# First layer's feed-forward: two dense masked experts against tokens sorted into 33 tiles

## The chip, the cores and the metric

One program on one core of a Trainium2 chip. The metric is device time of one execution in microseconds. TensorE does matrix products and transposes, VectorE and ScalarE elementwise work, GpSimd elementwise work and indirect transfers, SyncE (SP) issues the plain transfers.

## What is computed

Two transformer layers on x of 4 x 1024 tokens by 256, all in float32. Each layer is `x = x + ga * attention(norm(x) * (1 + ca) + sa)`, then `x = x + gb * ffn(norm(x) * (1 + cb) + sb)`; the six vectors per batch entry come from a small product of a condition with `wmod`. In layer 0 attention is a linear one: with sigma = elu + 1 of q and k (64 wide), a causal cumulative sum of k v, and a retrieval from a fixed memory, mixed and projected by `w_o`. The feed-forward of layer 0:

```python
top1 = jnp.argmax(softmax(xf @ gate_w.T), axis=-1)              # two routed experts
one_hot = jax.nn.one_hot(top1, N_ROUTING, dtype=xf.dtype)
masked = xf[None, :, :] * one_hot.T[:, :, None]
h = jax.nn.relu(jnp.einsum('end,edh->enh', masked, w1) + b1[:, None, :])
expert_out = jnp.einsum('enh,ehd->end', h, w2) + b2[:, None, :]
routing_output = expert_out.sum(axis=0)
shared = jax.nn.relu(xf @ sw1 + sb1) @ sw2 + sb2                # every token
return (routing_output + shared).reshape(B, S, D)
```

The hidden width is 1024. A token's row is masked to zero for the expert that it did not choose, but that expert's `relu(b1) @ w2` and both `b2` are still added. Layer 1 is a windowed attention and a mixture of 16 experts with 2 per token, 640 places per expert and a shared expert; the change leaves it as it is except for its first steps.

## The kernel before, in words

Every engine has its own program, in fixed order, and they meet by semaphores. Float32 products that matter are done as three products of a high and a low float32r part (`product3`, lines 406 to 410): high x high, high x low, low x high.

`setup` loads small tensors and `wmod`, transposes and gates. `layer0` goes over 8 chunks of 4 x 128 = 512 tokens (`turn`, a loop in registers for chunks 1 to 6). In a turn TensorE walks through 24 steps (3 experts of 8 blocks of 128 hidden units). Step i is `up(c, i)`, 6 products of 512 columns into a bank of Y, and `down(c, i - 2)`, another 6 with the weights as stationary side. ScalarE applies bias and relu (line 572) and casts the high part (575), VectorE takes the low part (693). Expert 0 is the shared one; for the other two GpSimd multiplies the input by a mask (lines 515 and 522). Between the steps stand the attention and the inputs of the next chunk: `attn_in`, `attn_qkv`, `attn_scores`, `attn_values`, `attn_turn`, `attn_out`, `inputs_in` and `gate`, and `result` of the chunk before: ScalarE scales Y (581), TensorE transposes it (839), VectorE adds it to x (697). x stays in SBUF. SP loads the weights and zeroes `expert_rows` in DRAM (504).

`layer1_attention` then works on 8 chunks with its own turns; its first operations are the norm of chunks 0 and 1, read from x. `shared_and_routing` and `experts` follow; they are the same in both kernels.

## Time and profile before

| what | value |
|---|---|
| median of 3 runs | 1584.42 us (1578.51 to 1585.75) |
| span of the profiled execution | 1584.9 us |
| TensorE busy | 1362.8 us (86%) |
| VectorE, ScalarE, GpSimd busy | 895.3, 702.2, 507.1 us |
| chunk loop of layer 0 | 99.0 to about 788 us |
| first norm of layer 1 | 794.42 us |
| start of the last stage (experts) | about 1226 us |

The span runs from the first to the last instruction of one profiled execution; it and the runs agree. Busy time counts instructions in work, and for TensorE each product's full latency, overlapped ones once. What bounds a stage is read from the stage's own stretch, not from the shares of the whole.

### The profile page before, as it was taken

How to read it: one execution, taken by the hardware profiler on the slowest of the kernel's cores; microseconds unless marked ns; L12 is line 12 of the kernel's file. 1: busy time of each engine (PE TensorE's matmuls, PEld its weight loads, DVE VectorE, ACT ScalarE, POOL GpSimd, SP SyncE). 2: the span in 40 equal slices, each digit the busy share in tenths (PEclk: the TensorE clock that was granted, in tenths of full speed). 3: DMA queues.
4: the chain of work that ended last, by engine and by line, in shares of the span. 5: the costliest groups of instructions: out<-in, count | busy, mean ns of one | idle time of the engine just before them, and what ended most of it. 6: DMA issues, size and time to landing. Idle time of an engine off the chain costs nothing. (4 is left out here: it accounts for less than half of the span.)

```text
span 1584.9 us, 21263 instructions
## 1 busy us (share of the span) xinstructions
PE 1362.8 (86%) x7153; PEld 1137.7 (72%) x7153; DVE 895.3 (56%) x1766; ACT 702.2 (44%) x1261; POOL 507.1 (32%) x334
## 2 busy tenths in 40 slices
PE   4669999999999999999948888775898888888886
PEld 3447777777777777777737776664687888888885
DVE  2233534434443534343265889875654888888883
ACT  1344545545354545444424434432343554555551
POOL 0531111102011111102010324221375377777775
PEclk9579999999999999999968889886999899999998
DMA  2399500000000000000020000004355244344342
GB/s 67 140 205 129 54 0 1 0 0 0 0 0 0 0 0 0 0 0 1 1 91 1 14 14 22 17 27 134 110 192 173 72 109 119 96 106 103 98 78 25
DMA packets 89924, 87.25 MB, mean 55 GB/s; under 512 B 9111, under 2 KB 86017, under 8 KB 89876
## 3 DMA queue, kind: packets, MB, share of 16 engines
q1 hardware_dynamic: 74224, 71.40, 18.6%
q0 software_dynamic: 14592, 14.90, 4.8%
q8 instruction: 27, 0.44, 0.1%
q10 hardware_dynamic: 1060, 0.34, 0.1%
q14 instruction: 21, 0.17, 0.0%
HBM read 48.58 MB, written 37.90 MB: 55 GB/s over the span
## 5 line engine op out<-in xcount | busy, mean ns | idle before, releaser
L693 DVE TENSOR_TENSOR f_hidl<-f_hid,f_hidh 128x512 fp32r<-128x512 f32 x192 | 144.5, 756 | 348.9 <-ACT f_hidh L575 348.9
L572 ACT ACTIVATE f_hid<-Y,b 128x512 f32<-128x512 f32 x192 | 132.9, 692 | 305.8 <-PE Y L410 304.9
L408 PE MATMUL X<-expert_hin,ew_h 128*128 128x320 f32 (+1 forms) x384 | 126.8, 330 | 44.6 <-DVE expert_hin L1531 35.3
L408 PE MATMUL Y<-f_hidh,w2h 128*128 128x512 f32 x384 | 153.0, 398 | 11.8 <-ACT f_y L581 11.8
L409 PE MATMUL Y<-f_hidl,w2h 128*128 128x512 f32 x384 | 152.2, 396 | 0.0
L410 PE MATMUL Y<-f_hidh,w2l 128*128 128x512 f32 x384 | 152.0, 396 | 0.0
L1927 POOL DMA_INDIRECT out<-expert_out,ew_idx x80 | 130.3, 1628 | 31.2 <-issue 19.5
L409 PE MATMUL X<-expert_hin,ew_h 128*128 128x320 f32 (+1 forms) x384 | 123.8, 322 | 0.0
L410 PE MATMUL X<-expert_hin,ew_l 128*128 128x320 f32 (+1 forms) x384 | 123.6, 322 | 0.0
L575 ACT CAST f_hidh<-f_hid 128x512 fp32r<-128x512 f32 x192 | 119.1, 620 | 8.6
L408 PE MATMUL Y<-f_hS,w1h 128*128 128x512 f32 x256 | 108.3, 423 | 3.9 <-DVE f_hS L689 3.9
L408 PEld LDWEIGHTS X<-expert_hin,ew_h 128*128 128x128 f32 (+1 forms) x384 | 73.8, 192 | 49.2 <-issue 42.9
L2022 DVE SCALAR_TENSOR_TENSOR ew_gains<-gbrow,ew_weight,ew_gains 128x256 f32<-128x256 f32 x240 | 105.2, 499 | 1.8 <-ACT ew_gains L1982 1.3
L409 PE MATMUL Y<-f_hS,w1h 128*128 128x512 f32 x256 | 102.2, 399 | 0.0
L410 PE MATMUL Y<-f_hS,w1l 128*128 128x512 f32 x256 | 102.0, 399 | 0.0
L408 PEld LDWEIGHTS Y<-f_hidh,w2h 128*128 128x128 f32 x384 | 72.8, 190 | 32.2 <-issue 14.7
L522 POOL TENSOR_TENSOR f_hS<-f_hS,f_masks 128x1024 fp32r<-128x1024 f32 x16 | 37.6, 2375 | 160.1 <-PE Y L410 160.1
L386 POOL TENSOR_TENSOR lnf_y<-lnf_vareps,mhalf 128x4 f32<-128x4 f32 x8 | 10.8, 1353 | 242.8 <-DVE lnf_vareps L362 242.8
L409 PEld LDWEIGHTS Y<-f_hidl,w2h 128*128 128x128 f32 x384 | 72.6, 189 | 17.5
L410 PEld LDWEIGHTS Y<-f_hidh,w2l 128*128 128x128 f32 x384 | 72.3, 188 | 17.7
L1676 POOL DMA_INDIRECT expert_rows<-x,slot x64 | 66.5, 1039 | 55.8 <-issue 55.0
L1939 POOL TENSOR_TENSOR ew_l<-ew_raw,ew_h 128x1408 fp32r<-128x1408 f32 x15 | 58.4, 3894 | 70.6 <-ACT ew_h L1969 70.6
(348 smaller groups left out, 3398.6 us busy)
## 6 DMA issues: line engine op xcount, KB each, us to landing
expert_rows<-zeros SPq DMA_DIRECT2D x1, 10320.0 KB, 90.8
ew_rows<-expert_rows SPq DMA_DIRECT2D x16, 645.0 KB, 4.4
ew_raw<-in_L_ffn_w_gate SPq DMA_DIRECT2D x16, 352.0 KB, 4.8
ew_raw<-in_L_ffn_w_up SPq DMA_DIRECT2D x16, 352.0 KB, 5.9
x_residual<-c_x SPq DMA_DIRECT2D x8, 512.0 KB, 2.9
sw_rows<-x SPq DMA_DIRECT2D x8, 512.0 KB, 5.7
sw_stream<-x_residual SPq DMA_DIRECT2D x8, 512.0 KB, 5.2
ew_rawd<-in_L_ffn_w_down SPq DMA_DIRECT2D x16, 256.0 KB, 6.4
```

The costliest lines, as they stand in the source:

```text
L386: pool.tensor_tensor(ln.y[:], ln.ve[:], mhalf[:], ALU.pow).then_inc(done, 1)
L408: pe.matmul(out, wh, xh, start=start, stop=False)
L409: pe.matmul(out, wh, xl, start=False, stop=False)
L410: return pe.matmul(out, wl, xh, start=False, stop=stop)
L522: pool.tensor_tensor(hS[:, i], hS[:, i].bitcast(F32), masks[:, 1:2].to_broadcast([P, T2, TOK]), ALU.mult).then_inc(masked, 1)
L572: act.activation(hid[:, i % 2], Y[:, i % 2], ACT.Relu, bias=w["b1"][:, e, h:h + 1]).then_inc(fa, 1)
L575: act.copy(hidh[:, i % 3], hid[:, i % 2]).then_inc(fa, 1)
L693: v.tensor_tensor(hidl[:, i % 3], hid[:, i % 2], hidh[:, i % 3].bitcast(F32), ALU.subtract).then_inc(low, 1)
L1676: pool.indirect_dma_start(dram["rows"], bass.IndirectOffsetOnAxis(slot[:, kk, tt:tt + 1], 0), tiles[:, tt, :], None, bounds_check=SLOTS - ...
L1927: pool.indirect_dma_start(dram["out"], bass.IndirectOffsetOnAxis(idx[:, un.q, j:j + 1], 0), sw.out[:, un.q, j, :], None, compute_op=ALU.ad ...
L1939: pool.tensor_tensor(wgu[1][:, q], raw[:, q], wgu[0][:, q].bitcast(F32), ALU.subtract).then_inc(split, 1)
L2022: ins = v.scalar_tensor_tensor(out=g, in0=k["gbrow"][:, b, :], scalar=wt[:, un.q, b, j:j + 1], in1=g, op0=ALU.mult, op1=ALU.add)
```

## The change

`setup` and `layer0` become one block. The experts of layer 0 are split in two parts.

Part one goes over the 8 chunks, written out (turns -1 to 7). In turn c TensorE does the 8 steps of the shared expert of chunk c (`up`, `down`), and between them the attention of chunk c + 2 (`turn_a` to `values_a`) and the second half and the input of chunk c + 1 (`turn_b`, `out_b`, `h_b`, `rank_b`). The down product has the tokens as stationary side, so its result needs no transpose. Normalization goes to ScalarE; modulation of the input is by rows on VectorE. The gate is a row sum on VectorE; a running count (scan and a product with a triangle) gives every token a place, tokens of expert 0 from below, those of expert 1 from above, and GpSimd scatters the input rows to `ffn_rows` in DRAM.

Part two goes over 33 tiles of 128 rows of `ffn_rows`. Each tile belongs to one expert; `n0 <= i * P` compares a register, and the weights are addressed by it. Results go to `ffn_out`. `krow` is the constant row `b2 + b2 + sb2 + relu(b1) @ w2` of the expert not chosen. Layer 1 gathers the rows back, multiplies by the gate row and adds them to x, for chunks 0 and 1 on VectorE, for the others on GpSimd. `expert_rows` is zeroed in part two from ScalarE's queue. `gate` has three operations for four. The weights of the routed experts are loaded and split during turns 0 to 3.

```diff
+            def scatter(c):
+                pool.wait_ge(sv_slot, SL(c, "slot"))
+                for b in range(B):
+                    pool.indirect_dma_start(dram["ffn_rows"], bass.IndirectOffsetOnAxis(slots[:, c, b:b + 1], 0), hB[:, b, :], None,
+                                            bounds_check=S0 - 1, oob_is_err=False).then_inc(sent, 16)
...
+            def gate_b(c):
...
+                    ins = v.scalar_tensor_tensor(out=junk[:, b], in0=hB[:, b], scalar=1.0, in1=gwd[:], op0=ALU.mult, op1=ALU.mult, accum_out=g4[:, b:b + 1])
...
+                v.tensor_scalar(pick[:], g4[:], 0.0, None, ALU.is_gt).then_inc(bv, 1)
+                v.tensor_tensor_scan(cum[:, j + 1:j + 1 + B], keep4[:], pick[:], cum[:, j:j + 1], ALU.mult, ALU.add).then_inc(bv, 1)
...
+            def slot_b(c):
+                j = slice(B * c, B * c + B)
+                v.wait_ge(bt, BT(c, "rank"))
...
+                v.tensor_tensor(slotf[:], place[:, j], X[:, 3, RANK:RANK + B], ALU.subtract).then_inc(sv_slot, 1)
+                v.tensor_tensor(pick[:], pick[:], down_place[:, j], ALU.mult).then_inc(sv_slot, 1)
+                v.wait_ge(sv_slot, SL(c, "down"))
+                v.tensor_tensor(slots[:, c, :], slotf[:], pick[:], ALU.add).then_inc(sv_slot, 1)
...
             def up(c, i):
+                    pe.wait_ge(bv, BV(c, "lo1"))
...
-                    ins = product3(pe, Y[:, i % 2], w["w1h"][:, e, t_, cols], w["w1l"][:, e, t_, cols],
+                    ins = product3(pe, Y[:, i % 2], w1[:, t_, 0, cols], w1[:, t_, 1, cols], hS[:, 0, t_], hS[:, 1, t_], t_ == 0, t_ == T2 - 1)
...
             def down(c, i):
...
+                q = step(c, i) % 3
+                for b in range(B):
+                    o = Y[:, 2 + b // 2, (b % 2) * D:(b % 2 + 1) * D]
+                    pe.matmul(o, hidh[:, q, bs[b]], w2[:, i, 0], start=i == 0 and b % 2 == 0, stop=False)
+                    pe.matmul(o, hidh[:, q, bs[b]], w2[:, i, 1], start=False, stop=False)
+                    ins = pe.matmul(o, hidl[:, q, bs[b]], w2[:, i, 0], start=False, stop=i == HT0 - 1 and b % 2 == 1)
+                ins.then_inc(downs, 1)
...
+            for c in TURNS:
+                for i in range(HT0):
+                    if i < 2 and isF(c - 1):
+                        down(c - 1, HT0 - 2 + i)
+                    if i == 0 and isA(c + 2):
+                        turn_a(c + 2)
+                    if i == 1 and isB(c + 1):
+                        turn_b(c + 1)
+                    if i == 2 and isA(c + 2):
+                        qk_a(c + 2)
+                    if i == 3 and isB(c + 1):
+                        out_b(c + 1)
+                    if i == 4 and isA(c + 2):
+                        v_a(c + 2)
+                    if i == 5 and isA(c + 2):
+                        scores_a(c + 2)
...
+                    if i == 6 and isB(c + 1):
+                        h_b(c + 1)
+                    if isF(c):
+                        up(c, i)
+                        if i >= 2:
+                            down(c, i - 2)
+                    if i == 7:
+                        if isA(c + 2):
+                            values_a(c + 2)
+                        if isB(c + 1):
+                            rank_b(c + 1)
+                    if c == NC - 2 and i == 5:
+                        pe.wait_ge(low_w, NW)
+                        pe.wait_ge(ba, BA(NC - 1, "combT"))
+                        for o in range(2):
+                            for h in range(HT0):
+                                for j in range(2):
+                                    ins = pe.matmul(X[:, 2, o * D:(o + 1) * D], rb1[:, o, h:h + 1].to_broadcast([P, P]), rw2[:, o, h, j].bitcast(F32),
+                                                    start=h == 0 and j == 0, stop=h == HT0 - 1 and j == 1)
+                        ins.then_inc(krow_pe, 1)
...
+            def rows_in_(i):
+                pe.wait_ge(rows_in[i % 4], 16 * (i // 4 + 1))
+                reach(pe, pv_in, i)
...
+                    ins = pe.transpose(X[:, 3, t_ * P:(t_ + 1) * P], hr[:, i % 4, t_ * P:(t_ + 1) * P], ident[:])
...
+            def up2(i, e):
+                pe.wait_ge(pv_in, i + 1)
+                reach(pe, pv_v, i - 1)
...
+                q = i % 2
+                for t_ in range(T2):
+                    for j, hl in ((0, 0), (0, 1), (1, 0)):
+                        for g in range(2):
+                            ins = pe.matmul(Y[:, 2 * q + g], hsT[:, q, j, t_], rw1[:, bass.ds(e, 1), t_, hl, g * TOK:(g + 1) * TOK].rearrange("p o n -> p (o n)"),
+                                            start=t_ == 0 and j == 0 and hl == 0, stop=t_ == T2 - 1 and j == 1)
+                ins.then_inc(pt_up, 1)
+
+            def turn2(i):
+                pe.wait_ge(pv_v, i + 1)
+                reach(pe, pv_h, 2 * i)
+                for h in range(HT0):
+                    ins = pe.transpose(X[:, h // 4, (h % 4) * P:(h % 4 + 1) * P], V2[:, h * P:(h + 1) * P], ident[:])
+                ins.then_inc(pt_h, 1)
+
+            def down2(i, e):
+                reach(pe, pv_y, PY(i - 1, "out"))
+                if i == 0:
+                    pe.wait_ge(krow_v, KV(0, "row1"))
+                for h in range(HT0):
+                    if h % 4 == 0:
+                        pe.wait_ge(pv_h, 2 * i + h // 4 + 1)
+                    pe.matmul(X[:, 2], hid2[:, 0, h], rw2[:, bass.ds(e, 1), h].rearrange("p o i n -> p (o i n)"), start=h == 0, stop=False)
+                    ins = pe.matmul(X[:, 2, D:2 * D], hid2[:, 1, h], rw2[:, bass.ds(e, 1), h, 0].rearrange("p o n -> p (o n)"), start=False, stop=h == HT0 - 1)
+                ins.then_inc(pt_down, 1)
+
+            rows_in_(0)
+            down(NC - 1, HT0 - 2)
+            rows_in_(1)
...
+            n0 = pe.value_load(n0u[0:1, 0:1], min_val=0, max_val=B * S)
+            last = None
+            for i in range(NTILE):
+                e = n0 <= i * P
+                up2(i, e)
+                if i:
+                    down2(i - 1, last)
+                turn2(i)
+                if i + 2 < NTILE:
+                    rows_in_(i + 2)
+                last = e
+            down2(NTILE - 1, last)
...
+            def hid_high(i):
+                act.wait_ge(pt_h, i + 1)
+                for g in range(2):
+                    act.activation(hid2[:, 0, 4 * g:4 * g + 4].rearrange("p h n -> p (h n)"), X[:, g], ACT.Relu).then_inc(pa_h, 1)
...
+            for i in range(NTILE):
+                if i == 4:
+                    act.wait_ge(endv, EV(0, "zero"))
+                    act.dma_start(dram["rows"].rearrange("(p q) (i r) -> p (q i) r", p=P, i=2),
+                                  zeros.unsqueeze(1).to_broadcast([P, 2 * SLOTS // P, ROW // 2])).then_inc(zero_out, 16)
...
+            def bias(i, e):
+                v.wait_ge(pt_up, i + 1)
+                reach(v, pt_h, i)
...
+                v.tensor_tensor(V2, Y[:, 2 * (i % 2):2 * (i % 2) + 2].rearrange("p a n -> p (a n)"),
+                                b1rows[:, bass.ds(e, 1), :].rearrange("p o n -> p (o n)"), ALU.add).then_inc(pv_v, 1)
...
+            def hid_low(i):
+                for g in range(2):
+                    v.wait_ge(pa_h, 2 * i + g + 1)
+                    v.scalar_tensor_tensor(out=hid2[:, 1, 4 * g:4 * g + 4].rearrange("p h n -> p (h n)"), in0=X[:, g], scalar=0.0,
+                                           in1=hid2[:, 0, 4 * g:4 * g + 4].rearrange("p h n -> p (h n)").bitcast(F32),
+                                           op0=ALU.max, op1=ALU.subtract).then_inc(pv_h, 1)
...
+            def out(i, e):
+                v.wait_ge(pt_down, i + 1)
+                reach(v, stored[i % 2], 16 * (i // 2))
+                v.tensor_tensor(y2[:, i % 2], X[:, 2, 0:D], krow[:, bass.ds(e, 1), :].rearrange("p o n -> p (o n)"), ALU.add).then_inc(pv_y, 1)
+                v.wait_ge(pv_y, PY(i, "row"))
+                v.tensor_tensor(y2[:, i % 2], y2[:, i % 2], X[:, 2, D:2 * D], ALU.add).then_inc(pv_y, 1)
...
+            def gather(c):
+                for b in range(B):
+                    pool.indirect_dma_start(G[:, c % 2, b, :], None, dram["ffn_out"], bass.IndirectOffsetOnAxis(slots[:, c, b:b + 1], 0),
+                                            bounds_check=S0 - 1, oob_is_err=False).then_inc(g_in[c % 2], 16)
+
+            def ffn_add(c):
+                pool.wait_ge(g_in[c % 2], 16 * B * (c // 2 + 1))
+                pool.tensor_tensor(G[:, c % 2], G[:, c % 2], gbrow0[:], ALU.mult).then_inc(g_p, 1)
+                pool.wait_ge(g_p, GA(c - 2, "gated"))
+                pool.tensor_tensor(x[:, :, c, 0:D], x[:, :, c, 0:D], G[:, c % 2], ALU.add).then_inc(g_p, 1)
+                pool.wait_ge(g_p, GA(c - 2, "x"))
+
+            gather(0)
+            gather(1)
             norm(0)
+            pool.wait_ge(g_v, GA(0, "x"))
+            gather(2)
             norm(1)
+            pool.wait_ge(g_v, GA(1, "x"))
+            gather(3)
```

## Rows read from the trace of the kernel before

**Rows 1.** The page: busy time of TensorE, share of the span, instructions.
```profile
PE 1362.8 (86%) x7153; PEld 1137.7 (72%) x7153; DVE 895.3 (56%) x1766; ACT 702.2 (44%) x1261; POOL 507.1 (32%) x334
```

**Rows 2.** The table by stretches, one chunk of layer 0.
```profile
core 0: us, PE busy (x) PEld busy (x) DVE busy (x) ACT busy (x) POOL busy (x), PEclk, DMA share, GB/s
...
366.00:455.00 89.00, 87.31 (x397) 67.68 (x396) 37.31 (x76) 43.41 (x78) 11.66 (x6) 0.98 0.00 0
```

**Rows 3.** Order of time, GpSimd: start, duration, line, operation.
```profile
361.35 4.55 POOL L515 TENSOR_TENSOR f_hE<-f_hS,f_masks 128x1024 fp32r<-128x1024 f32 x2 [17.92 <-DVE f_hS L689]
...
450.38 4.55 POOL L515 TENSOR_TENSOR f_hE<-f_hS,f_masks 128x1024 fp32r<-128x1024 f32 x2 [17.92 <-DVE f_hS L689]
```

**Rows 4.** The page, costliest groups: columns as the page's key says.
```profile
L408 PE MATMUL Y<-f_hidh,w2h 128*128 128x512 f32 x384 | 153.0, 398 | 11.8 <-ACT f_y L581 11.8
```

**Rows 5.** Order of time, TensorE: chunk loop of layer 0, an expert of layer 1.
```profile
401.72 0.40 PE L409 MATMUL Y<-f_hidl,w2h 128*128 128x512 f32 x1
401.95 0.39 PE L410 MATMUL Y<-f_hidh,w2l 128*128 128x512 f32 x1
...
1256.98 0.28 PE L410 MATMUL Y<-ew_dh,expert_actl 128*128 128x256 f32 x1
1257.10 0.28 PE L408 MATMUL Y<-ew_dh,expert_acth 96*128 96x256 f32 x1
```

**Rows 6.** Order of time, TensorE: what lies between the products in that chunk.
```profile
370.75 1.04 PE L839 MATMUL X<-ident,f_y 128*128 128x128 f32 x8
...
383.79 3.65 PE L749 MATMUL X<-a_hT,wqkT 128*64 128x512 f32 x8
...
425.25 1.99 PE L789 MATMUL X<-wog,a_combT 64*128 64x256 f32 x8
...
442.15 1.88 PE L800 MATMUL X<-f_h,gwd 128*128 128x512 f32 x4
```

**Rows 7.** A group of the page and one line: VectorE, 512 and 1024 wide.
```profile
L693 DVE TENSOR_TENSOR f_hidl<-f_hid,f_hidh 128x512 fp32r<-128x512 f32 x192 | 144.5, 756 | 348.9 <-ACT f_hidh L575 348.9
...
L666 DVE TENSOR_TENSOR x<-x,X x8: 1221/1222/1223, 76.6 to 692.9; 128x1024 f32 x6, 128x1024 f32<-128x1024 f32 x2
```

**Rows 8.** The start: row groups and q/k at the slow clock; first product.
```profile
25.15 6.08 PE L319 MATMUL Y<-wm,scb 128*64 128x256 f32 x16
...
49.56 5.82 PE L749 MATMUL X<-a_hT,wqkT 128*64 128x512 f32 x8 [2.99 <-ACT a_hT L401]
...
806.91 4.32 PE L319 MATMUL Y<-wm,scb 128*128 128x256 f32 x16
...
L408 PE MATMUL Y<-f_hS,w1h x256: 393/394/795, 99.0 to 783.0; 128*128 128x512 f32 x128
```

**Rows 9.** Instructions of one line: count, ns min/median/max, first and last start.
```profile
L824 PEldq ALU_OP  x132: 32/32/32, 184.9 to 709.5; - x132
...
L408 PEld LDWEIGHTS Y<-f_hS,w1h x256: 186/188/330, 99.0 to 782.7; 128*128 128x128 f32 x128
```

**Rows 10.** The zeroing transfer, and the border to layer 1.
```profile
L504 SPq DMA_DIRECT2D expert_rows<-zeros x1: 2575/2575/2575, 86.7 to 86.7; - x1
...
expert_rows<-zeros SPq DMA_DIRECT2D x1, 10320.0 KB, 90.8
...
788.08 2.90 ACT L581 ACTIVATE f_y<-Y,gbb,mod 128x128 f32<-128x128 f32 x8 [2.81 <-PE Y L410]
...
794.42 1.40 DVE L355 BATCH_NORM_STATS2 ln1a_stats<-x 128x6 f32<-128x256 f32 x4 [0.33 <-PEq L417]
```

**Rows 11.** Indirect transfers of today; GpSimd at the second turn of layer 1.
```profile
L1676 POOL DMA_INDIRECT expert_rows<-x,slot x64 | 66.5, 1039 | 55.8 <-issue 55.0
...
828.04 2.35 POOL L1009 TENSOR_TENSOR x<-x,bog 128x1024 f32<-128x1024 f32 x1 [2.36 <-DVE xn L379]
...
853.00 1.02 POOL L386 TENSOR_TENSOR ln1a_y<-ln1a_vareps,mhalf 128x4 f32<-128x4 f32 x1 [22.62 <-DVE ln1a_vareps L362]
...
889.25 1.02 POOL L386 TENSOR_TENSOR ln1f_y<-ln1f_vareps,mhalf 128x4 f32<-128x4 f32 x1
```

More of the change, by code:

```diff
@@ L297 @@
-SMALL_LOADS = 15
-VROWS = 50
+S0 = (NT + 1) * P
+NTILE = NT + 1
+VROWS = 40
+SMALL_LOADS = 13
+LN_VEC0 = "stats aggr eps sq sqv half rstd nb".split()
 def x_of(a):
@@ L454, in layer0 @@
[L454 to L462 removed]
+        work = t("f_parts", [P, 6 * TOK], F32R)
@@ L477, in step, with raw @@
-        def step(c, i):
-            return STEP(c, "0") + i
-        def pipeline(eng, start, turn, end):
-            start()
-            turn(0, True, False)
-            with eng.Fori(1, NC - 1) as c:
-                turn(c, True, True)
-            turn(NC - 1, False, True)
-            end()
+        def raw(i):
+            r = raw01[:, i] if i < 2 else stag[:, i % 2]
+            return r.rearrange("p (h n) -> p h n", n=D) if parts[i][3] else r
+        sems = lambda *names: (sem(n, s) for n in names)
@@ new lines, in layer0 @@
+        BV = Steps(["x"] + LN_VEC0 + "hm h gate pick scan pickb priorb lo0 lo1".split())
+        SL = Steps("slotf down slot")
+        BP, BA, BT = Steps(LN_POOL), Steps("combT xn hi0 hi1"), Steps("combT out hT0 hT1 rank")
+        junk, zrow, trif = tmp, memn[:].rearrange("p b d -> p (b d)"), memn[:].rearrange("p b d -> p (b d)")[:, 0:P]
+        causalf = memn[:].rearrange("p b d -> p (b d)")[:, P:2 * P]
+        zeros = zrow[:, 0:ROW // 2]
+        zero_out = sem("zeros_stored", s)
+        sent, zsent = sems("scattered", "zeros_scattered")
@@ L604, in turn @@
-            def turn(c, ahead, behind):
-                for i in range(NSTEP):
-                    hidden(c, i)
-                    if behind and i == 1:
-                        result(c - 1)
-                    if ahead and i == 4:
-                        attn_h(c + 1)
-                    if ahead and i == 6:
-                        attn_sigma(c + 1)
-                    if ahead and i == 14:
-                        attn_comb(c + 1)
-                    if ahead and i == 19:
-                        inputs(c + 1)
@@ new lines, in _ @@
+            h_a(0)
+            split(0)
+            sigma_a(0)
+            v_a(0)
+            xn_a(1)
+            split(1)
+            act.wait_ge(st, ST(0, "cb"))
+            act.add(cbrow[:].rearrange("p b d -> p (b d)"), Y[:, 0:2].rearrange("p a n -> p (a n)"), 1.0).then_inc(sa, 1)
+            split(2)
+            act.wait_ge(st, ST(0, "sb"))
+            act.copy(sbrow[:].rearrange("p b d -> p (b d)"), Y[:, 2:4].rearrange("p a n -> p (a n)")).then_inc(sa, 1)
+            split(3)
+            act.wait_ge(st, ST(0, "gb"))
@@ new lines, in newton_b, with mod_b @@
+            def newton_b(c):
+                norm_newton(v, lnb, bv, BV, c, bp, BP(c, "pow"))
+                v.scalar_tensor_tensor(out=lnb.nb[:], in0=lnb.mv[:, :, 0], scalar=-1.0, in1=lnb.y[:], op0=ALU.mult, op1=ALU.mult).then_inc(bv, 1)
+            def mod_b(c):
+                v.wait_ge(ba, BA(c, "xn"))
+                v.wait_ge(sa, SA(0, "sb"))
+                v.tensor_tensor(hB[:], hB[:], cbrow[:], ALU.mult).then_inc(bv, 1)
+                v.wait_ge(bv, BV(c, "hm"))
+                v.tensor_tensor(hB[:], hB[:], sbrow[:], ALU.add).then_inc(bv, 1)
@@ L734, in _ @@
+            in_low(0)
+            in_low(1)
+            result(NC - 1)
+            v.wait_ge(krow_v, KV(0, "row1"))
+            last = None
+            for i in range(NTILE):
+                e = n0 <= i * P
+                bias(i, e)
+                if i:
+                    out(i - 1, last)
+                hid_low(i)
+                if i + 2 < NTILE:
+                    in_low(i + 2)
+                last = e
+            out(NTILE - 1, last)
         @block.tensor
         def _(pe):
-            bs = [slice(b * P, (b + 1) * P) for b in range(B)]
@@ L1027, in turn @@
                     bias(c)
+                if isinstance(c, int) and c <= 2:
+                    for j in ((3, 4), (5, 6), (7,))[c]:
+                        ffn_add(j)
+                        if j + 2 < NC:
+                            gather(j + 2)
                 if d:
```

1117 lines of the change are left out of this document (637 added, 480 removed).

## Prediction, made before the changed kernel was run

> **What bounds the kernel now.** I read the page first: TensorE is busy for 1362.8 of 1584.9 us (86%), the next engine 56% [rows 1]. The chain of waits places nearly all of its pieces behind 1226 us, in the last stage; the change doesn't touch that stage, so I left the chain. Next the table by stretches: the loop over the eight chunks of layer 0 runs from 99 to 788 us, one chunk takes 89.0 us (two starts of `mask` on GpSimd, 361.35 and 450.38), and in it TensorE is busy 87.31 of 89.00 at a granted clock of 0.98, so nearly always 2.4 GHz, VectorE 37.31 and ScalarE 43.41 [rows 2, 3]. So this loop is bound by TensorE's work, not by a wait: the one large wait of that engine in it is 11.8 us in all, for `f_y` at seven chunk borders [rows 4]. There a 512-column product starts every 0.2333 us (401.72 to 401.95, and so on without a gap), and a 256-column one with a new stationary block every 0.12 us (1256.98 to 1257.10) [rows 5]. A busy sum in the table of groups counts each product's whole latency (398 ns) and would overstate this, so all prices below are distances between starts.
>
> **Removed: one of three units of products.** Each chunk now has 3 x 8 steps of 12 products: 288 x 0.2333 = 67.2 us. The other 21.8 us of its 89.0 are attention, transposes, the gate product and the wait. Afterwards a chunk's turn has only the shared expert: 48 up products of 512 columns (11.2) and, since the down product now has tokens as stationary side and `w2` moving, 96 of 256 columns (11.5), together 22.7 us. Of the 21.8, these go: the transposes of `f_y` (1.04), the gate product (1.88, now a VectorE row sum) and half of the q/k product (3.65 / 2, as q and k share one 128-column block) [rows 6], and the wait of 11.8 / 7 = 1.7 for the ScalarE result. That leaves 15.4, and a turn of 38.1 us. The rank product adds about 0.1; with a small loss at the input transposes below I take 38.4.
>
> **Can the others keep 38 us?** VectorE per turn: four 1024-wide operations (1.22), thirteen 512-wide (0.76 in the mean), six 256-wide (0.42), two norms of about 2.8, four gate sums of 0.5, a dozen small ones of 0.17, and 1.2 waiting for the pow: 4.9 + 9.9 + 2.5 + 5.6 + 2.0 + 2.0 + 1.2 = 28 us [rows 7]; the norm's first part is the row at 794.42 [rows 10]. ScalarE has 24 pairs of activation (0.69) and cast in its 43.41 us and will have eight, so some 23. GpSimd: four scatters at 1.04 plus 0.3 each (5.4), a 2.4 us add, two pows, and in four turns two splits of 2.35. None fills the turn, but they are strictly in order. The longest chain is out_b, add (1.2), norm (2.0), pow (1.2), correction (0.9), normalize on ScalarE (1.4), `cbrow` and `sbrow` (2.4), then the transposes at step 6: about 15 us from the start of out_b at step 3, where TensorE has about 14 us of steps and inserts to lay beside it. So it is late by about 1 us, which I priced (38.4); the splitting of the next `hS` waits for up(c, 7) but lies beside one down step and the values products of the turn (about 6 us). Turns 0 to 5 are full: 6 x 38.4 = 230. Turn 6 has no attention but 32 full-precision products for `krow`; L789's four such products of 256 columns took 1.99 us, so they take 16 us on TensorE, and the turn 44. Turn 7 takes 23. Sum 297 us, for 689 before (99 to 788).
>
> **The start.** At the cold clock, from before's rows: transposes of the small loads until 14, modulation columns (a third of 10.4) until 18, the normed chunk 21, gate rows 27 (6.1), q/k 30 (half of 5.8), v 32, the second row group 36 (4.3), scores and values 47 (about 8), two more row groups 56 [rows 8]. Turn -1 then has the chain above at the slow clock, to 79, the second chunk's values to 87 and the third's transposes to 88.5. So the first product moves from 99.0 to 88 us [rows 8]. If the clock rises early it is 75, if the chain stretches 99: these are the ends.
>
> **Added: 33 tiles.** On TensorE a tile has 12 up products and 8 down products of 512 columns (20 x 0.2333 = 4.67), 8 of 256 (0.96), and 8 + 2 transposes at 1.04 / 8 = 0.13 (1.3): 6.9 us. Beside it VectorE has the bias (1.22), two 512-wide differences (1.4), two output adds (0.8) and one input difference (0.4), 3.9 us; ScalarE 1.8. The loop is skewed by one tile: ScalarE and the first VectorE half after the turn take 1.4 us, both halves 2.1, and the next tile's up products of 2.8 lie beside them; the bias (1.2) lies beside the previous tile's down products (2.8). So TensorE bounds it, 33 x 6.9 = 228. The weights' address comes from a register: the trace has no product with such an operand, but it has 132 register operations of TensorE, 32 ns each, before its `down` steps (L824), where the distance between products doesn't change [rows 9]. Bounds: nothing, if two such operations per product hide; 0.19 us per product (the length of a weight load, rows 9) if a product whose address is being worked out no longer overlaps its load. The first is the nearer row, since these very operations hide in today's loop. Two operations are 0.064 us, hidden beside 0.2333; beside the 0.12 of the short products part may show, and I take 0.04: 8 x 0.04 x 33 = 11 us. The Trainium skill (TensorE: Matmul & The Clock Gate, "Wait — 56ns, not 53.3ns?") says that with hardware decode off the sequencer spends about 62 ns on a matmul, which would bound short ones; no run here shows which decoder is on. By it a short product would need an estimated 0.062 + 0.064 = 0.126 us, and the sum would be 2 us instead of 11.
>
> Around the tiles: the last chunk's result goes through VectorE (1.2) and GpSimd (2.4) before the first bias, 3 us exposed. The zeroing of `expert_rows` moves from SP to ScalarE at tile 4; its issue took 2.6 us and its 10.3 MB 90.8 us to land [rows 10], so one tile is late by 3 us, and the landing lies beside some 190 us of tiles that are left. With that cover gone it would cost up to 90.8 less the four tiles already asked for, 63 us. The row loads are asked for over two tiles (14 us) ahead and such a transfer takes about 4, so contention with the zeroes costs nothing up to tripled latency. The end: last split 2.1, down 2.8, output 0.8, store with landing 3.4, block border 1: 10 us. The tiles are 228 + 11 + 3 + 3 + 10 = 255 us, in the place of the 6.4 between 788.0 and 794.4 [rows 10].
>
> **Layer 1.** Its first norm started at 794.4 on a chunk in SBUF. Now each chunk's four gathers (priced as today's scatters, 1.04 + 0.3 each [rows 11]) come first: 5.3, landing 3.5, two 1024-wide VectorE operations 2.4: 11.3 us; chunk 1 adds 2.4. GpSimd does the chunks 2 to 7 (4.7 us of adds, 5.3 of gathers each). In turn 0 this is 20 us between its bias (828 to 830) and the next pow (853), 23 free, so hidden; in turn 2, route's pow directly follows the bias (889.25) and comes 4.7 late, of which I count 2.3 as the two shorter `gate`s give 1.4 back [rows 11]. Layer 1 is 16 us longer. If GpSimd's cover were gone in every turn, 30.
>
> **Sum.** 1584.9 - 794.4 + 88 + 297 + 255 + 16 = 1446.5, say 1447 us. The profiled execution (1584.9) and the median of the runs (1584.4) are the same within 0.5 us, so nothing is shifted.
>
> **Rivals.** (a) *Loads don't overlap*: a register-addressed product waits for its address before its weight load is pulled ahead, 28 x 0.19 = 5.3 us per tile, 33 x 5.3 = 175 instead of 11: 1611, slower than before. It decides from 0.16 us lost per product on. For it: no such product was ever in the trace, and a load lasts 188 ns. Against: register operations on the same sequencer cost nothing today. 5%. (b) *Sequencer bound*: the comparison of n0 with the tile's place, scaled and added, is worked out anew for each product, five operations, on top of the dispatch of load and product. That dispatch is at most the 0.13 of a transpose [rows 6]; with 0.1 it makes 28 x (0.1 + 5 x 0.032) + 1.3 = 8.6 us per tile instead of 7.25, 45 more: 1492. 13%. For it: `e` is an expression of a register and not a value; against: it may be kept after its first use. (c) *The in-order engines bound the turns*: VectorE waits for a pow or for GpSimd behind the scatters while the next `hidl` is due, and the splitting of `hS` isn't covered, 8 us per turn (the turn 46): 7 x 8 = 56 more, 1503. For it: the chain of 15 us beside 14, with eight changes of engine in it; against: VectorE has 10 us free. 14%. (d) *It doesn't do what it says*, tiles and loads serialise by the DMA or the code's fetch at 2 us a tile and more: 1515 and up, but below 1580. 3%. The forecast: 65%.
>
> **Range and chances.** Lower end: start at 75, no loss in the turns (6 x 37.1), tiles at 6.9 without extras: 1447 - 13 - 8 - 11 - 5 = 1410; I take 1405. The upper end takes in (b) and (c): 1510. Above lie (a) and (d), below little. Faster by over 0.5% (8 us, about what can be told from no change): 0.94; within it 0.01, a part of (d); slower 0.05, which is (a).
>
> **What would show it.** The distance from one turn's first up product to the next, 38.4 (46: rival c); VectorE waits on the pow of `lnb` and TensorE's on `b_h`. In the tile loop the distance between the same product of two tiles, 7.2 us; 8.6 with register operations in rows between products is (b), 12 with gaps before each product is (a). First product at 88, 33 tiles after about 385, layer 1 at 640, its later stages the same length as before; granted clock at the 2.4 GHz level through both loops. It is wrong if TensorE idles more than 2 us in a tile or the turns carry gaps of more than 3 us.

## The result, and the profile after

The changed kernel takes 1451.3 us (median of 4 runs, 1449.32 to 1457.5) where the kernel before takes 1585.1: ratio 0.916, 95% interval 0.913 to 0.920. Its profiled execution has a span of 1447.6 us; the forecast was 1446.5, rounded to 1447. The page of the changed kernel, busy time of the engines (for [rows 1]):

```profile
PE 1217.4 (84%) x7223; PEld 1076.9 (74%) x7224; DVE 937.5 (65%) x1928; ACT 566.6 (39%) x1059; POOL 553.8 (38%) x395
```

TensorE has 145 us less work, the span is 137 us shorter. Where the sum and the trace meet, in the sum's own order (times of the trace are starts of instructions):

| step | predicted | measured |
|---|---|---|
| first product of chunk 0 | 88 | 87.7 |
| turns 0 to 7, and 3 us before the tiles | 300 | 313.7 (87.7 to 401.4) |
| 33 tiles with register work and zeroing | 242 | 225.2 (401.4 to 626.6) |
| end of the tiles | 10 | 3.1 |
| layer 1 and later, against before | +16 | +27.4 |
| span | 1446.5 | 1447.6 |

Only the first and the last line are right; errors of +25 and -24 us cancel. The table by stretches for a turn with weight splitting (turn 2), turn 6 (with `krow`) and 150 us of tiles (for [rows 2]; columns as there). The first two are cut just before the values products at the end of a turn, so the second still holds those of turn 5; from first up product to first up product, turn 6 is 40.1 us (336.7 to 376.7):

```profile
core 0: us, PE busy (x) PEld busy (x) DVE busy (x) ACT busy (x) POOL busy (x), PEclk, DMA share, GB/s
163.20:204.30 41.10, 38.31 (x239) 33.24 (x239) 25.48 (x70) 22.35 (x42) 13.28 (x10) 0.96 0.12 39
328.50:374.60 46.10, 46.10 (x264) 40.75 (x263) 19.99 (x54) 13.96 (x24) 7.03 (x6) 0.96 0.07 21
450.00:600.00 150.00, 150.00 (x851) 129.57 (x850) 82.59 (x134) 29.74 (x66) 0.00 (x0) 1.00 0.62 95
```

In these 150 us of tiles TensorE never stops and keeps 2.4 GHz; in a turn it is idle for 2.8 of 41.1 us and below its full clock. The tiles in detail: products and register operations of one line, then the order of time (for [rows 5, 9]):

```profile
L1143 PE MATMUL Y<-rw,f_hS x396: 388/394/495, 401.4 to 618.0; 128*128 x192, 128*128 128x512 f32 x6
L1143 PEldq FUSED_REGOPS  x256: 46/46/99, 400.8 to 608.0; - x128
...
L1161 PEldq ALU_OP  x256: 32/32/39, 409.1 to 617.9; - x128
```

```profile
499.87 0.39 PE L1161 MATMUL X<-rw,f_parts 128*128 x1
500.10 0.28 PE L1162 MATMUL X<-rw,f_parts 128*128 x1
500.22 0.39 PE L1161 MATMUL X<-rw,f_parts 128*128 x1
500.45 0.28 PE L1162 MATMUL X<-rw,f_parts 128*128 x1
500.57 1.04 PE L1151 MATMUL X<-ident,f_gated 128*128 128x128 f32 x8
...
507.27 0.93 PE L1151 MATMUL X<-ident,f_gated 128*128 128x128 f32 x7
```

Register operations of 32 or 46 ns stand beside the products (a tile has 8 of each, for its 12 up and 16 down products), and a 512-column product still takes 0.23 us and a 256-column one 0.12 us to the next start. A tile is 6.70 us (500.57 to 507.27). The loop's 225.2 us are 33 of these, 221, and waits of 2.1 us in the first tile and 1.5 before the last down products.

The border to layer 1 (for [rows 10, 11]), GpSimd and then VectorE in order of time:

```profile
630.44 1.05 POOL L1313 DMA_INDIRECT gathered<-ffn_out,slots  x1 [225.52 <-POOLq L250]
...
634.40 1.00 POOL L1313 DMA_INDIRECT gathered<-ffn_out,slots  x1 [0.30 <-issue]
```

```profile
626.62 0.42 DVE L913 TENSOR_TENSOR f_hid<-X,a_exp 128x256 f32<-128x256 f32 x1 [2.63 <-PE X L1162]
...
640.88 1.23 DVE L1464 TENSOR_TENSOR gathered<-gathered,gbrow 128x1024 f32<-128x1024 f32 x1 [13.38 <-DMA gathered<-ffn_out,slots]
642.14 1.23 DVE L1466 TENSOR_TENSOR x<-x,gathered 128x1024 f32<-128x1024 f32 x1
643.40 1.40 DVE L184 BATCH_NORM_STATS2 ln1a_stats<-x 128x6 f32<-128x256 f32 x4
```

The four gathers are issued until 635.4, their rows are there at 640.9, and the first norm starts 16.8 us after the last product of the tiles.

### The profile page after: what moved, and what is told of

Same layout as the page of the kernel before. It is cut to its first block and busy times, and to the rows that moved or that the text cites. A ratio compares the mean times of both kernels' runs of the same rounds, so it can differ in the third digit from the quotient of the medians.

```text
span 1447.6 us, 21205 instructions
## 1 busy us (share of the span) xinstructions
PE 1217.4 (84%) x7223; PEld 1076.9 (74%) x7224; DVE 937.5 (65%) x1928; ACT 566.6 (39%) x1059; POOL 553.8 (38%) x395
## 5 line engine op out<-in xcount | busy, mean ns | idle before, releaser
L242 PE MATMUL X<-expert_hin,ew_h 128*128 128x320 f32 (+1 forms) x384 | 129.3, 337 | 42.7 <-DVE expert_hin L1875 33.7
L1313 POOL DMA_INDIRECT gathered<-ffn_out,slots x32 | 34.6, 1081 | 236.9 <-POOLq L250 225.5
L242 PEld LDWEIGHTS X<-expert_hin,ew_h 128*128 128x128 f32 (+1 forms) x384 | 75.8, 197 | 47.3 <-issue 38.5
L648 ACT ACTIVATE f_parts<-X 128x512 fp32r<-128x512 f32 x66 | 35.8, 595 | 178.5 <-PE X L1151 178.5
L797 DVE TENSOR_TENSOR f_parts<-f_hid,f_parts 128x512 fp32r<-128x512 f32 x64 | 49.5, 776 | 81.2 <-ACT f_parts L569 81.1
L1143 PE MATMUL Y<-rw,f_hS 128*128 (+1 forms) x396 | 100.5, 402 | 0.0
L1161 PE MATMUL X<-rw,f_parts 128*128 (+1 forms) x264 | 93.9, 393 | 1.5 <-DVE f_parts L906 1.5
L1143 PEld LDWEIGHTS Y<-rw,f_hS 128*128 128x128 f32 x396 | 71.9, 188 | 15.1
L566 ACT ACTIVATE f_hid<-Y,b 128x512 f32<-128x512 f32 x64 | 44.3, 692 | 83.9 <-PE Y L244 83.9
L243 PEld LDWEIGHTS X<-expert_hin,ew_h 128*128 128x128 f32 (+1 forms) x384 | 75.9, 198 | 0.0
L244 PEld LDWEIGHTS X<-expert_hin,ew_l 128*128 128x128 f32 (+1 forms) x384 | 75.3, 196 | 0.0
L1050 PE MATMUL Y<-sw,f_parts 128*128 128x256 f32 x256 | 75.1, 293 | 0.0
L1051 PE MATMUL Y<-sw,f_parts 128*128 128x256 f32 x256 | 74.4, 291 | 0.0
L1052 PE MATMUL Y<-sw,f_parts 128*128 128x256 f32 x256 | 74.1, 289 | 0.0
L1162 PE MATMUL X<-rw,f_parts 128*128 (+1 forms) x264 | 73.8, 280 | 0.0
```

The lines of the kernel that those rows point to most:

```text
L242: pe.matmul(out, wh, xh, start=start, stop=False)
L243: pe.matmul(out, wh, xl, start=False, stop=False)
L244: return pe.matmul(out, wl, xh, start=False, stop=stop)
L1050: pe.matmul(o, hidh[:, q, bs[b]], w2[:, i, 0], start=i == 0 and b % 2 == 0, stop=False)
L1051: pe.matmul(o, hidh[:, q, bs[b]], w2[:, i, 1], start=False, stop=False)
L1052: ins = pe.matmul(o, hidl[:, q, bs[b]], w2[:, i, 0], start=False, stop=i == HT0 - 1 and b % 2 == 1)
```

## Why a turn takes 41 us

TensorE's waits from 90 to 330 us, then VectorE and GpSimd around one of them, in turn 2 and in turn 4, and TensorE behind it:

```profile
PE X L1011 <- DVE b_h L747: 13.0, 6, 3.3
```

```profile
188.03 1.01 POOL L220 TENSOR_TENSOR lnb_y<-lnb_vareps,mhalf 128x4 f32<-128x4 f32 x1 [7.02 <-DVE lnb_vareps L736]
189.01 2.40 POOL L441 TENSOR_TENSOR rw<-staging,rw 128x1024 fp32r<-128x1024 f32 x1
189.07 2.35 DVE L197 TENSOR_TENSOR lnb_q<-lnb_y 128x4 f32<-128x4 f32 x1 [1.18 <-POOL lnb_y L220]
...
192.26 2.08 ACT L551 ACTIVATE b_h<-x,lnb_nb,lnb_y 128x256 f32<-128x256 f32 x4 [2.49 <-DVE lnb_nb L740]
196.91 1.97 PE L1011 MATMUL X<-ident,b_h 128*128 128x128 f32 x8 [2.79 <-DVE b_h L747]
...
276.13 0.17 DVE L197 TENSOR_TENSOR lnb_q<-lnb_y 128x4 f32<-128x4 f32 x1 [1.18 <-POOL lnb_y L220]
281.78 1.09 PE L1011 MATMUL X<-ident,b_h 128*128 128x128 f32 x8 [0.62 <-DVE b_h L747]
```

The first correction of the norm is an operation on 128x4 elements. In turn 4 it takes 0.17 us. In turn 2 it starts 0.06 us after GpSimd's split of a weight (L441) and takes 2.35 us, until that split ends. The splits are issued right behind the pow in turns 0 to 3, and in each of the four this operation takes 2.35 to 2.37 us and ends with the split. So of the 2.8 us that TensorE waits, 2.2 are VectorE standing behind GpSimd and 0.6 are the chain itself. The Trainium skill (SBUF — State Buffer, "SBUF: two separate sides") says that VectorE, in an operation with two SBUF inputs, and GpSimd, when it reads SBUF, hold their shared port pair for a whole instruction, and the later one waits. The trace agrees: 2.35 us in place of 0.17.

The wait has a second price. TensorE's clock behind it:

```profile
192.00:194.00 2.00, 2.00 (x15) 1.78 (x14) 1.73 (x5) 1.74 (x4) 0.00 (x0) 1.00 0.40 133
194.00:196.00 2.00, 0.12 (x2) 0.00 (x0) 1.59 (x2) 1.91 (x4) 0.00 (x0) 1.00 0.37 129
196.00:198.00 2.00, 1.09 (x5) 1.09 (x6) 2.00 (x5) 1.60 (x4) 0.00 (x0) 0.62 0.00 0
198.00:200.00 2.00, 2.00 (x9) 1.74 (x8) 1.44 (x10) 0.00 (x0) 0.00 (x0) 0.53 0.00 0
200.00:202.00 2.00, 2.00 (x16) 1.86 (x15) 0.00 (x0) 1.08 (x2) 0.00 (x0) 1.00 0.00 0
```

After 2.8 us of idleness it is granted 1.2 GHz for about 3 us, and the eight transposes take 1.97 us in place of 1.09. Such a fall follows each of the 32 waits of 2.8 to 3.9 us for `b_h` in turns 0 to 3 of the eight traces that have `h_b` at step 6, and none of the 16 waits of 0.6 to 1.0 us in their turns 4 and 5.

## The experiments

All medians are of 4 runs where nothing else is said, ratios are to the kernel before, with the 95% interval. Single executions of the changed kernel and its variants spread over 10 us and more, so differences under about 8 us are read from the traces. The runs were made on more than one chip, and the kernel before took 1582.7 to 1588.0 us beside them; the ratios take account of that, the differences to 1451.3 do not. Where a turn's length is given without its marks, it is from one turn's first up product to the next.

**Constant addresses.**

```diff
...
-                e = n0 <= i * P
+                e = int(i > NT // 2)
...
```

> The weights, the bias row and the constant row of each tile are addressed by a constant (tiles 0 to 16 the first expert, 17 to 32 the second) in place of the register; a tile that belongs to the other expert is computed with the wrong weights. Theory (register addressing is free, the loop runs at the product pitch): 1451 us, within 0.3% of the changed kernel, tiles still 6.7 to 6.8 us apart. Rival (part of each short product's register work shows, as my 0.04 us per product had it): up to 11 us less, 1440. Rival (a tile waits once for its comparison): 0.1 to 0.2 us per tile, 3 to 6 us less.

1448.3 us (1433.7 to 1461.4), ratio 0.912 (0.906 to 0.918). The tile loop has no register operation left and took 227.8 us against 225.2. Nothing was gained: register addressing is free here. The execution that was profiled was at the upper end for another reason, turns of 44 to 46 us: there the granted clock fell behind the values products of every turn 0 to 3 as well, in the trace above only in turn 3 and briefly in turn 2. Three more traces whose turns 1 to 3 are as in the changed kernel (short krow, eight tiles twice, early rows) have turns of 44.2 to 45.3 us too.

**h_b one step later.**

```diff
-                    if i == 6 and isB(c + 1):
+                    if i == 7 and isB(c + 1):
                         h_b(c + 1)
```

> TensorE transposes the next chunk's modulated input (h_b) one step later, at step 7 in place of 6, behind up(c, 6) and down(c, 4). Theory (the 2.8 us wait for b_h in each turn is only a matter of the place): the wait is covered by the 2.8 us of the step that now lies before it, while the splitting of hS has to wait for up(c, 7) anyway; seven turns x 2.8 us less = 20 us, less what turns up at the splitting: 15 to 19 us less, 1432 to 1436. Rival (the chain of engines bounds the turn): the wait moves to the next turn's first up product (waiting for the low part of hS) or to rank_b, and the time stays within 4 us of 1451.

1430.7 us (1425.9 to 1433.5), 0.904 (0.900 to 0.908): 20.6 us less than the change, a little more than the theory's 15 to 19. TensorE's waits in the same stretch of time:

```profile
PE X L1011 <- DVE b_h L747: 1.5, 2, 1.1
```

Two of its turns:

```profile
117.60:154.60 37.00, 37.00 (x241) 32.13 (x240) 25.84 (x71) 22.25 (x42) 13.82 (x10) 1.00 0.14 44
154.60:194.40 39.80, 39.80 (x239) 34.66 (x239) 25.48 (x70) 22.13 (x42) 13.30 (x10) 0.91 0.12 41
```

Same work, no idle time in either, 2.8 us apart: the second is longer by its clock alone, which fell here:

```profile
156.00:158.00 2.00, 2.00 (x11) 1.61 (x10) 0.79 (x1) 0.32 (x1) 0.59 (x1) 0.89 0.05 12
158.00:160.00 2.00, 2.00 (x8) 1.63 (x8) 0.00 (x0) 0.00 (x0) 0.00 (x0) 0.50 0.68 258
```

From 155.0 to 160.9 us TensorE is in `values_a`, 16 products of 65 columns in full precision (two rows of the trace each). The expectation of the next run calls them 24.

**Values in three parts.** `values_a` is cut into `memory_a`, `local_a` and `state_a`, put before `up(c, 7)`, between it and `down(c, 5)`, and behind; h_b at step 7.

```diff
...
+                    if spread:
+                        memory_a(c + 2)
                     if isF(c):
                         up(c, i)
+                        if spread:
+                            local_a(c + 2)
                         if i >= 2:
                             down(c, i - 2)
...
```

> The transposes h_b at step 7, as in the run before, and the 24 short full-precision products of values (65 columns), which stood together, in three parts before, between and behind the wide products of step 7. In the run with h_b late two turns took 37 and 38 us and the others 39.5 to 40.6; in those the granted clock went to 0.50 for 7 us from the middle of values on (157 to 164 us). Theory (that stretch of short products is what lets the clock fall): the clock stays at 1.00 in every turn, the turns take 37 us, 5 x 2.5 = 12 us less than with h_b late alone: 1418. Rival (the fall has another cause, or comes with every change of work): turns of 39 to 40 us as before, 1428 to 1432.

1420.7 us (1415.5 to 1422.4), 0.895 (0.891 to 0.900); the theory had 1418. One turn of it; its neighbours on both sides took 37.1 as well:

```profile
194.30:231.45 37.15, 37.15 (x240) 32.11 (x239) 25.68 (x71) 22.32 (x42) 13.77 (x10) 1.00 0.09 30
```

So the stretch of short products does lower the clock, in most turns though not in all: with h_b late alone it fell in the turns 1 to 5. With values in three parts it still fell in two turns, 0 and 4, for 3.4 us each (turns of 39.1 and 38.4 us), so the theory's "in every turn" did not hold.

**Values in three parts, h_b back at step 6.**

> Values in three parts, but h_b back at step 6. It separates the two causes of the lower clock. Theory (TensorE's idle wait for b_h in itself makes the clock fall behind it): each turn has the wait of 2.8 us and then some 3 to 4 us at 0.5, 4 to 4.5 us more than the 37 us of the turns without either; 6 x 4.2 = 25 us above the version with both edits, 1446. Rival (only the short products do it): the wait alone, 6 x 2.8 = 17 us more, 1437, and a clock of 1.00 behind the wait.

1437.2 us (1429.8 to 1441.1), 0.906 (0.902 to 0.910), the rival's number. But its trace shows the clock falling behind the wait, which the rival excluded:

```profile
240.00:242.00 2.00, 0.50 (x3) 0.50 (x4) 1.97 (x4) 2.00 (x5) 0.00 (x0) 0.72 0.01 4
242.00:244.00 2.00, 2.00 (x9) 1.90 (x9) 1.93 (x13) 0.19 (x1) 0.00 (x0) 0.50 0.00 0
```

Both were right in part. The turns 1 to 3 with 2.8 us of waiting took 41.4, 42.7 and 42.7 us (between starts of the values products), 4 to 6 more than 37.1; the turns 4 and 5 wait 0.6 us and took 37.8 each at a clock of 1.00. I had multiplied by six turns what only the turns with a weight split pay: GpSimd's splits sit in four of them.

```profile
241.50 1.97 PE L1020 MATMUL X<-ident,b_h 128*128 128x128 f32 x8 [2.80 <-DVE b_h L747]
...
280.60 1.09 PE L1020 MATMUL X<-ident,b_h 128*128 128x128 f32 x8 [0.61 <-DVE b_h L747]
```

**Most of krow left out.**

```diff
-                            for h in range(HT0):
-                                for j in range(2):
+                            for h in (0, HT0 - 1):
+                                for j in ((0,), (1,))[h > 0]:
```

> Of the 32 full-precision products of krow 28 are left out, so that the constant row is wrong. Theory (they run exposed on TensorE at 0.5 us each, as I priced them at 16 us): 14 us less, 1437. Rival (turn 6 is held by its chain of the other engines, since it has no attention of its own and yet measured 46.1 us, and the products partly lie in gaps): 5 to 9 us less, 1442 to 1446.

1443.8 us (1439.9 to 1448.5), 0.912 (0.908 to 0.916), 7.5 less: the rival's range. In the changed kernel the row shows 13.97 us without a gap, 12.2 of them for the 28 products left out. The stretch without them took 38.0 us in place of 46.1, 8.1 less for 12.2 cut. 2.18 us came back as a wait for `b_h`, which the krow products had covered. The rest is not of this edit: the clock is 0.91 in place of 0.96 because it fell for 6.8 us, not 3.4, behind the values products, before krow's place. Behind the wait of 2.18 us it stayed at 1.00. (The expectation says that this turn has no attention and yet took 46.1 us; those 46.1 us hold the values products of turn 5, and turn 6 itself took 40.1.)

```profile
354.80 13.97 PE L1119 MATMUL X<-rw,rb 128*128 128x256 f32 x64
```

```profile
337.80:375.80 38.00, 35.82 (x208) 31.26 (x208) 19.08 (x54) 13.99 (x24) 7.01 (x6) 0.91 0.07 25
```

**The kernel before with 18 of 24 steps.** `NSTEP = 2 * HT0 + 2`, the inserted steps moved up to fit.

> The kernel before with six of its 24 steps of each chunk left out (six of the eight hidden blocks of the last expert), attention and input steps moved up to fit 18 steps. It prices the work that the change takes away. Theory (the old chunk loop is bound by TensorE's products at 0.2333 us): 8 chunks x 6 steps x 12 products x 0.2333 = 134 us less than the kernel before, 1451. Rival (the other engines or waits held part of the turn): under 120 us less, 1465 and more.

1469.1 us (5 runs, 1461.7 to 1471.1), 0.929 (0.925 to 0.933), 114 us less than the 1582.7 beside it: the theory's 134 fails, and the rival's mark, under 120, is the one that was met. The distance between chunks fell from 89.03 to 74.60 us (two starts of `mask`, for [rows 3]; then TensorE's waits for the norm's result), 14.4 for 72 products that cost 16.8 at 0.2333. Most of the difference is a new wait of up to 1.9 us per turn, since the norm had to move forward with the rest:

```profile
391.87 4.56 POOL L515 TENSOR_TENSOR f_hE<-f_hS,f_masks 128x1024 fp32r<-128x1024 f32 x2 [14.40 <-DVE f_hS L689]
...
466.47 4.56 POOL L515 TENSOR_TENSOR f_hE<-f_hS,f_masks 128x1024 fp32r<-128x1024 f32 x2 [15.97 <-DVE f_hS L689]
```

```profile
PE X L393 <- DVE xn L379: 11.2, 6, 1.9
```

So the rival was right that a wait holds part of the turn, but it is one that the edit brought. The price of the removed products stands (14.4 + 1.9 is 16.3 of 16.8), and shortening a TensorE-bound turn uncovers the chains that it hid, as in the change itself.

**Eight tiles twice.** Tiles 0 to 7 are loaded, computed and stored twice.

> The first eight tiles are worked on twice (41 tiles in place of 33; the second store of a tile waits for the first). It prices a tile by a slope. Theory (TensorE's products bound the loop): 8 x 6.75 = 54 us more in the profiled span, 1502. With my predicted tile (6.9 plus 0.33 for the register work) it would be 58 us more; rival (loads and stores of rows bind somewhere): more than 60.

One execution: 1511.1 us, span 1509.4; the loop took 285.8 us against 225.2, 60.6 more. The rival's mark, but by my edit: the second stores wait for the first, VectorE's output then waits for stores (12.1 us), and behind that row loads came late:

```profile
470.15 0.44 PE L1131 MATMUL X<-ident,a_xn 128*128 128x128 f32 x2 [1.22 <-DMA a_xn<-ffn_rows]
...
485.34 0.44 PE L1131 MATMUL X<-ident,a_xn 128*128 128x128 f32 x2 [1.57 <-DMA a_xn<-ffn_rows]
```

As a slope it is inconclusive; the tile's 6.70 us rests on the distance in the changed kernel.

**The zeroes twice.**

```diff
+                    act.dma_start(dram["rows2"].rearrange("(p q) (i r) -> p (q i) r", p=P, i=2),
+                                  zeros.unsqueeze(1).to_broadcast([P, 2 * SLOTS // P, ROW // 2])).then_inc(zero_out, 16)
```

> A second transfer of 10.3 MB of zeros, to a buffer that nothing reads, issued right behind the first at tile 4. Theory (the zeroing hides: TensorE waits for no row load, and 200 us of tiles are left): no change, 1451, though in the run with 41 tiles, whose stores I had slowed, row loads came late by 1.2 to 1.8 us in the same stretch, so up to 5 us more may show. Rival (row loads and stores share the engines with the zeros and are on the edge of being late): tiles between 420 and 600 us take 7.5 us and more, 10 to 25 us more in all.

1512.3 us (6 runs, 1501.2 to 1523.8), 0.954 (0.951 to 0.958): 61 us more, which neither theory had. The tiles beside the zeroes (500 to 550 us) were not slowed; ScalarE was held. Its order of time, TensorE's longest wait, and a stretch with the zeroes still flowing:

```profile
424.88 0.66 ACTq L655 DMA_DIRECT2D expert_rows<-a_mem  x1
...
425.58 69.05 ACTq L657 DMA_DIRECT2D expert_rows_again<-a_mem  x1
...
494.68 1.08 ACT L649 ACTIVATE f_parts<-X 128x512 fp32r<-128x512 f32 x2 [68.67 <-issue]
```

```profile
PE X L1164 <- DVE f_parts L909: 63.4, 2, 61.9
```

```profile
500.00:550.00 50.00, 50.00 (x287) 43.41 (x286) 27.04 (x45) 10.44 (x24) 0.00 (x0) 1.00 1.23 164
```

The second issue took 69.05 us where the first took 0.66: behind 10.3 MB in flight on that queue, the issuing engine itself stands. My price for the issue, 2.6 us of ScalarE, was safe only because a single transfer is asked for.

**Early rows.** Tiles from both ends, the rows of chunks 0 to 2 fetched during the loop.

```diff
+ORDER = [i // 2 if i % 2 == 0 else NT - i // 2 for i in range(NT + 1)]
...
+            for c in range(NEARLY):
+                for q in range(2):
+                    pool.wait_ge(stored[q], 16 * B * (c + 1))
+                for b in range(B):
+                    pool.indirect_dma_start(hB[:, b, :], None, dram["ffn_out"], bass.IndirectOffsetOnAxis(slots[:, c, b:b + 1], 0),
+                                            bounds_check=S0 - 1, oob_is_err=False).then_inc(early_in, 16)
...
+                pool.tensor_tensor(x[:, :, c, 0:D], x[:, :, c, 0:D], hB[:], ALU.add).then_inc(early_p, 1)
```

> The tiles are taken from both ends (0, 32, 1, 31, ...). The tokens of chunk c can only lie in the lowest and the highest 4(c+1) tiles, so GpSimd gathers the rows of chunks 0, 1 and 2 and adds them to x while the tile loop still runs; layer 1 gathers only 3 to 7. (ffn_out is first filled with rows of x, since a gather names the whole of it; a 4.3 MB transfer beside the turns.) Theory (layer 1 is late by its first gathers): its first norm starts 2 to 4 us after the last tile in place of 17, and the time falls by 16 to 22 us, to 1429 to 1435. Rival (layer 1's start is held by its weights and by TensorE's clock after the idle time): the norm starts early, but b_qk of chunk 0 only 5 us earlier, under 8 us less in all, 1443 and more.

1430.8 us (1423.9 to 1442.9), 0.903 (0.896 to 0.909): 20.5 less. Its last output of the tiles and first norm:

```profile
634.92 0.42 DVE L932 TENSOR_TENSOR f_hid<-X,a_exp 128x256 f32<-128x256 f32 x1 [2.84 <-PE X L1181]
...
638.01 1.41 DVE L186 BATCH_NORM_STATS2 ln1a_stats<-x 128x6 f32<-128x256 f32 x4 [2.21 <-PEq L252]
```

The norm starts 3.2 us after the last product (16.8 before), `b_qk` of chunk 0 15.2 us and of chunk 7 18.5 us earlier against that product. The rival falls.

**All four, with krow from split parts.**

```diff
...
-                                for j in range(2):
-                                    ins = pe.matmul(X[:, 2, o * D:(o + 1) * D], rb1[:, o, h:h + 1].to_broadcast([P, P]), rw2[:, o, h, j].bitcast(F32),
+                                for r, j in ((rb1h, 0), (rb1h, 1), (rb1l, 0)):
+                                    ins = pe.matmul(X[:, 2, o * D:(o + 1) * D], r[:, o, h:h + 1].to_broadcast([P, P]), rw2[:, o, h, j],
...
```

> All of it: h_b at step 7, values in three parts, early rows, and krow from three products of high and low parts of relu(b1) and w2 (48 of 256 columns) in place of 32 full-precision ones. Theory: 20 us less for h_b, 12 for the clock, 16 to 22 for the rows, and for krow 48 x 0.12 = 6 us in place of what 32 take, some 8 to 10 less: 1451 less 60 = 1391 (1385 to 1400). Rival (the parts cover each other, since the turns are then held by VectorE's and ScalarE's chain): 1405 and more.

1400.9 us (1397.6 to 1409.2), 0.885 (0.881 to 0.890): 50 less, not 60. Turn 6 took 31.6 us against 40.0 in the run with values in three parts, which lacks the krow edit. In the traces the first up product of the tiles came 33.3 us earlier than in the changed kernel, where the theory's three terms have 40 to 42: its 20 for h_b was a difference of medians, of which the traces show 15.6 in the turns. Layer 1 gave 14 for the rows. The stretch from the last `b_qk` on was 5 us shorter, which is within what it varies by itself (545.9 to 554.2 us in the twelve traces of the changed kernel and its variants).

> The version with all four edits once more, beside the changed kernel on the same chip. Theory: 1400 us (1396 to 1405), 50 us below the changed kernel. Rival (the first look was a lucky run, of the kind in which single executions of the changed kernel differ by 10 us): within 40 us of it.

> The changed kernel itself again, for the comparison above. The turns 1 to 3 of part one took 41 to 43 us in its profiled run and 44.3 in three kernels that have these turns unchanged. Theory (which of the two it is depends on how long the wait for b_h is, 2.8 or 3.5 us, and on how long the clock stays at 1.2 GHz behind it): single executions spread over some 10 us, 1445 to 1460, median 1450 to 1455. Rival (another chip's or run's effect on everything): the spread shows in layer 1 and the experts as well.

On one chip, 6 runs each: 1396.2 us (1390.7 to 1397.9), ratio 0.880 (0.878 to 0.883), against 1451.9 (1437.9 to 1487.0), 0.916 (0.912 to 0.919). The version with all edits is 56 us faster than the change, and its executions lie within 7 us. That is the theory's side: the first result of the version with all edits was not a lucky one. The changed kernel's spread is wider than expected. In the execution at 1487.0 the granted clock was 0.80, in the other five 0.90 to 0.92; why was not seen, and without it the median is 1449.3 and the distance 53. The expectation looked for the spread in part one, but of the 11.4 us between the two profiled executions of the changed kernel (spans 1447.6 and 1436.2) only 3.0 lie before the tiles and 8.3 behind the last `b_qk`. So here the rival, the spread shows in the later stages as well, holds.

## Why the prediction was right, and where it was not

The mechanism was right: TensorE's work at the distance between product starts sets both loops. The removed products cost what they were priced at (18 steps), the start moved to 87.7 us, no engine but TensorE bounds a tile between its first and its last, and rivals (a) and (b) fell with the register operations beside products of unchanged distance, and with constant addresses. The place of the total is luck in part. Point by point:

- *A turn of 38.4 us*: mis-sized, 41.5 in the mean of turns 0 to 5 (87.7 to 336.7 us, 249 where the sum has 230). The work was 37.0 at full clock, less than the 38.1 of my sum. I wrote that the chain to h_b is late by about 1 us; in turns 4 and 5 it is (0.6). (The pieces that I listed for that chain add up to 11 us with out_b, not to 15; the trace has 14.5 in turn 4, so the 15 stands and its list doesn't give it.) In turns 0 to 3 it is 2.8 to 3.3, because I counted GpSimd's splits as load of GpSimd and not as time in which VectorE stands. I also took 2.4 GHz for granted in both loops; here the step failed, since idleness of 2.8 us and the short products of values each bring stretches at 1.2 GHz. Rival (c) was this in part, VectorE held by GpSimd, at 3 us per turn in place of 8.
- *Turn 6 with krow, 44 us*: 40.1 by the mark of the prediction. The krow products took 14.0 where I had 16, the rest 26.1 where I had 28.
- *A tile of 6.9 us*: 6.70. I priced ten transposes by the duration of eight, 1.3 us, which counts the last one's latency; from first to last start with the next product they take 1.01 (500.57 to 501.58).
- *11 us for register operations*: nothing. The bound from the nearer row, nothing, would have been the better choice. I had assumed two such operations per product, and a down pair has one. The rule of the Trainium skill (TensorE: Matmul & The Clock Gate, "Wait — 56ns, not 53.3ns?") quoted there gave an estimated 0.126 us for a short product, with my two operations in it. The trace has 0.12, so it didn't bound, and no run here shows which decoder is on.
- *The end of the tiles, 10 us*: 3.1 from the last product. I added a down step that the 33 tiles already contained. And the zeroing's 3 us: its issue took 0.66 us and hid.
- *Layer 1, 16 us*: 27.4. Chunk 0 was later by the gathers' 5.0 us of issue and 5.5 of landing, and TensorE then started at 1.2 GHz: the granted clock is 0.60 and 0.72 in the two stretches of 25 us from 625 us on. Of the 27, 24.1 lie up to the last `b_qk` (24.2 in the second trace of the changed kernel) and 3.3 behind it, in the part that varies by itself (-5.0 in that second trace). Early rows show 15 to 18 of the 24 to be these gathers; the other 6 to 9 stay unassigned.

## To carry to other kernels

When a row of one engine is priced, look at what the engines that share a port with it issue at that moment: a 0.17 us operation on the critical chain lasted as long as the 2.4 us one that it met. A wait of 2.8 us of TensorE cost its own length and then 3 us at 1.2 GHz here, where waits of 0.6 us cost only themselves, so a transpose that waits belongs behind one more step of wide products. And when a total agrees, add up the terms against the trace: here errors of +25 and -24 us hid each other, and the two terms that were too small, the turns and layer 1, each pointed to an edit that was worth some 20 us.

## What the runs showed of the hardware that was not expected

- VectorE's operation on 128x4 elements takes 0.17 us, and 2.35 when GpSimd's 128x1024 subtraction started 0.06 us before it. That GpSimd's splits could be moved off the chain in place of the transposes was not tried.
- Behind 2.8 us of idleness TensorE is granted 1.2 GHz for some 3 us; behind 0.6 us, and once behind 2.18, it isn't, and behind some 2.1 us at the start of the tiles it is in four of the twelve traces of the change and its variants. A run of 16 full-precision products of 65 columns has the same effect without any idleness, for 3.4 or 6.8 us, in five of six turns with h_b late.
- An issue of 10.3 MB behind another of 10.3 MB on the same queue blocks its engine for 69.05 us; alone it takes 0.66. Row transfers on SP's queue were not held by it.
- Weights addressed by a register cost TensorE nothing: register operations of 46 or 32 ns beside products of 0.2333 and 0.12 us.
